# Another order of loads, fills and units at both ends of a cross-attention layer, with exponents over two banks in the last group

## The chip, the cores and the metric

One core of one Trainium2 chip runs the whole kernel. The metric is device time in microseconds (us) from start to end of one execution. The engines are named as in the profile: PE (TensorE; PEld is its weight load), DVE (VectorE), ACT (ScalarE), POOL (GpSimd) and SP (SyncE, which here only starts transfers).

## The reference, cut to what matters

A perceiver layer: 64 queries attend to 6272 context rows with 16 heads. Each head has two sub-heads of 4 dimensions, and the second softmax is subtracted from the first. A self-attention over the 64 rows and a mixture of experts follow.

```python
q = query @ qw.T + qb            # 64 x 128
k = key @ kw.T + kb              # 6272 x 128
v = value @ vw.T + vb
a1 = softmax(q1 k1^T / sqrt(4));  a2 = softmax(q2 k2^T / sqrt(4))
attn_output = (a1 - lam * a2) @ v * (1 - LAMBDA_INIT)
output = attn_output @ out_proj_weight.T + out_proj_bias
# then: layer norms, self-attention with relative bias (16 heads), router, 8 experts, top 2
```

## The kernel before, in words

The kernel is written by hand with semaphores: each engine has its own list of instructions and runs it in order, so an instruction that waits holds up everything behind it on its engine. Two heads make a group, so there are 8 groups (0 to 7).

**Fill.** The context is loaded transposed (`ctxT`, 128 x 6272) in chunks. A key unit (`k0` to `k13`) is one PE product of 448 context rows with the scaled key weights `wk16` (L1025). ACT writes the high half of an even unit (L869) and DVE the low half (L965, written below as "the low half of k6"); for odd units ACT makes a full copy (L874) and POOL splits it (L792, L794). SP then copies the halves into the stacked key tile `kst`. A value unit (`v0` to `v9`, L1034) projects 512 context rows, and ACT saves it (L861). The queries are projected in two parts: `q0` is group 0 (in bank 0), `q1` the seven others (in bank 7, the bank that `acc` names). The bias `bq` reaches their banks first, by four products with `pick` (L1133).

**First pass.** To find each row's maximum, a piece `m` (L1065) is a pair of products of 448 keys on PE, and DVE reduces it (L953). There are two buffers, so piece n waits until piece n-2 is reduced. A group has 14 pieces. After the 14th, DVE writes the negated maximum (L958), which `max_row` on PE adds to the queries (L1079, L1081).

**Second pass.** Each group has 13 pairs of ring entries (banks). PE writes the logits of a pair (L1097, 8 products), ACT takes the exponents, one instruction for each bank (L894), and PE multiplies them by the values into bank 7 (L1113). A group's sums are saved by ACT (L900) and added up by PE (L402). While group g is in its second pass, the pieces of group g+1 are in the first. Group 7 has no first pass beside it.

The list `ORDER` fixes the fill by hand, and `UNITS_AT` and `VALUES_AT` say after which pair of a group how many pieces and how many value products are issued. `BIAS_AT` is the pair of group 7 behind which PE computes the table of relative biases (L1194), and `SUMS_AT_ROW` and `SUMS_AT` place the sums L402. After group 7 comes the tail, a chain of small steps through self-attention, router and experts.

## Time and profile before

| | |
|---|---|
| median of 3 runs | 189.81 us (189.28 to 190.19) |
| the profiled execution's own time | 190.49 us |
| its span, first to last instruction | 188.4 us |
| PE busy | 177.3 us (94%) |
| DVE busy | 144.7 us (77%) |
| ACT busy | 134.1 us (71%) |
| POOL busy | 85.9 us (46%) |

The span is the part of the profiled execution in which instructions ran; 2.1 us lie around it. Busy shares are means over stages with different limits, so each stage has to be read by itself.

### The profile page before, as it was taken

The page shows a single profiled execution, that of the slowest core. Times are in us where ns is not written, and L with a number is a line of the kernel's source. Part 1 is how long each engine was busy: PE and PEld are TensorE (multiplying, and loading weights), DVE is VectorE, ACT ScalarE, POOL GpSimd, SP SyncE. Part 2 cuts the span into 40 slices and gives each one's busy share as a digit, 9 for nine tenths or more (in the row PEclk, how much of TensorE's full clock was granted, in tenths as well). Part 3 has the DMA queues.
Part 4 walks back from the last instruction along what each step waited for, and adds up shares of the span by engine and source line. Part 5 has one row for each costly group of instructions (what it writes and reads, how often), then busy time and mean ns, then how long its engine had stood idle before and what let it go on. Part 6 is the DMA issues. An engine that isn't in the chain of part 4 may idle for free.

```text
span 188.4 us, 5689 instructions
## 1 busy us (share of the span) xinstructions
PE 177.3 (94%) x2474; PEld 91.4 (48%) x2474; DVE 144.7 (77%) x204; ACT 134.1 (71%) x272; POOL 85.9 (46%) x79
## 2 busy tenths in 40 slices
PE   7899999999899999999999999999998988997993
PEld 2344467663344344344344335335334334674892
DVE  6468888888999999999999999999992010464382
ACT  3266553497769989998997997997999996032230
POOL 6466369302899999899999990000000000101000
PEclk9999999999999999999999999999999999799999
DMA  6987767585125315336235003100000020000000
GB/s 190 415 276 221 205 210 231 182 275 170 68 74 211 115 56 174 113 114 201 85 115 170 3 5 104 70 0 3 0 3 3 1 60 0 0 3 2 3 3 7
DMA packets 7432, 19.52 MB, mean 104 GB/s; under 512 B 2032, under 2 KB 4592, under 8 KB 7024
## 3 DMA queue, kind: packets, MB, share of 16 engines
q1 hardware_dynamic: 5888, 13.79, 22.4%
q0 software_dynamic: 1232, 4.46, 7.4%
q10 hardware_dynamic: 288, 0.92, 1.5%
q8 instruction: 19, 0.31, 0.7%
q14 instruction: 5, 0.04, 0.1%
HBM read 15.11 MB, written 3.25 MB: 97 GB/s over the span
## 4 chain that ended last, share of the span: by engine, by line
PE 76%; ACT 7%; issue 6%; DVE 6%; DMA 2%; POOLq 0%; POOL 0%; DVEq 0%
PE acc L1113 25%; PE ring L1097 15%; PE p L1065 11%; ACT probs L894 6%; PE ring L1025 6%; DVE mx L953 4%; PE ring L1034 3%; PE acc L1034 3%; DMA wa<-a_in 2%; PE p L429 2%; PE acc L402 2%; PE p L530 1%; PE ring L1081 1%; PE p L1025 1%; ACT vall L861 1%
## 5 line engine op out<-in xcount | busy, mean ns | idle before, releaser
L953 DVE TENSOR_REDUCE mx<-p 128x2 f32<-128x896 f32 x112 | 118.0, 1089 | 3.9 <-PE p L1065 3.3
L894 ACT ACTIVATE probs<-ring 128x512 f32<-128x512 f32 (+1 forms) x197 | 102.1, 572 | 10.3 <-PE ring L1097 9.3
L1113 PE MATMUL acc<-probs,vall 128*18 128x256 f32 x768 | 59.8, 385 | 1.5 <-ACT accs L900 0.5
L1097 PE MATMUL ring<-qmax,kst 64*128 64x128 f16 x743 | 42.4, 219 | 1.1 <-ACT probs L894 0.4
L1097 PEld LDWEIGHTS ring<-qmax,kst 64*128 64x128 f16 x743 | 24.1, 94 | 38.4 <-ACT probs L894 32.4
L1065 PE MATMUL p<-kst,qraw 64*128 64x448 f16 x224 | 41.0, 351 | 0.8 <-DVE mx L953 0.7
L597 POOL TENSOR_TENSOR rstd<-veps,power 64x1 f32<-64x1 f32 x3 | 1.7, 557 | 62.1 <-DVE veps L605 59.6
L822 POOL TENSOR_SCALAR ctxT<-ctxT 128x1024 f32<-128x1024 f32 (+1 forms) x9 | 23.6, 2624 | 3.7 <-DMA ctxT<-w_in 3.1
L1113 PEld LDWEIGHTS acc<-probs,vall 128*18 128x18 f32 x768 | 13.3, 96 | 21.5 <-ACT probs L894 16.9
L1065 PEld LDWEIGHTS p<-kst,qraw 64*128 64x128 f16 x224 | 12.2, 94 | 6.6 <-issue 3.0
L1025 PE MATMUL ring<-ctxT,wk 128*128 128x448 f32 x24 | 11.6, 578 | 0.0
L814 POOL DMA_DIRECT2D ctxT<-w_in x9 | 5.6, 620 | 10.5 <-ACT vall L861 8.4
L826 POOL TENSOR_TENSOR kparts<-ctxT,kparts 128x1024 f16<-128x1024 f32 (+1 forms) x5 | 9.7, 1943 | 0.4
L869 ACT ACTIVATE kparts<-ring,bk 128x448 f16<-128x448 f32 x6 | 3.8, 634 | 7.7 <-PE ring L1025 7.6
L826 POOL TENSOR_TENSOR ctxT<-ctxT 128x1024 f16<-128x1024 f32 x4 | 8.5, 2135 | 0.3
L792 POOL CAST kparts<-accs 128x448 f16<-128x448 f32 x7 | 3.9, 563 | 8.2 <-ACT accs L874 8.2
L965 DVE SCALAR_TENSOR_TENSOR kparts<-ring,bk,kparts 128x448 f16<-128x448 f32 x6 | 4.1, 681 | 4.6 <-ACT kparts L869 4.6
L1034 PE MATMUL acc<-wa,ctxT 128*128 128x128 f32 x50 | 7.2, 285 | 0.3 <-ACT vall L861 0.3
L794 POOL TENSOR_TENSOR kparts<-accs,kparts 128x448 f16<-128x448 f32 x7 | 7.2, 1034 | 0.6
L1034 PEld LDWEIGHTS acc<-wa,ctxT 128*128 128x128 f32 x50 | 6.3, 191 | 2.3 <-issue 1.4
L1034 PE MATMUL ring<-wa,ctxT 128*128 128x128 f32 x48 | 6.8, 286 | 0.0
L1034 PEld LDWEIGHTS ring<-wa,ctxT 128*128 128x128 f32 x48 | 5.9, 191 | 1.4 <-issue 1.4
(212 smaller groups left out, 174.3 us busy)
## 6 DMA issues: line engine op xcount, KB each, us to landing
kst<-key_parts SPq DMA_DIRECT2D x12, 392.0 KB, 3.9
ctxT<-w_in POOLq DMA_DIRECT2D x8, 512.0 KB, 4.2
key_parts<-kparts SPq DMA_DIRECT2D x7, 448.0 KB, 3.2
ctxT<-ctx_in SPq DMA_DIRECT2D x5, 448.0 KB, 7.6
ctxT<-ctx_in ACTq DMA_DIRECT2D x2, 448.0 KB, 5.1
kst<-kparts SPq DMA_DIRECT2D x14, 56.0 KB, 2.7
wb<-b_in SPq DMA_DIRECT2D x1, 614.5 KB, 7.1
kst<-key_parts SPq DMA_DIRECT2D x2, 224.0 KB, 3.1
```

The costliest lines, as they stand in the source:

```text
L794: nc.gpsimd.tensor_tensor(kparts[:, 1, k], kf[:, n % 2, :], kparts[:, 0, k], ALU.subtract).then_inc(klo_odd, 1)
L814: pool.dma_start(stage[:, n % 2, 0:k1 - k0], (w1_in, w2_in)[p][:, k0:k1]).then_inc(w_in[n % 2], 16)
L822: nc.gpsimd.tensor_scalar(w, w, WSCALE, None, ALU.mult).then_inc(w_scaled, 1)
L826: nc.gpsimd.tensor_tensor(part[:, 1, k0:k1], w, part[:, 0, k0:k1], ALU.subtract).then_inc(w_split, 1)
L894: nc.scalar.activation(probs[:, q % PROBS, s, 0:n, :], bank(RING_BANK[e])[:, 0:n * COLS].rearrange("p (i n) -> p i n", n=COLS), ACT.Exp, s ...
L953: nc.vector.tensor_reduce(mx[:, g % 2, :, u], p1[:, n % 2, :, 0:UK], AX.X, ALU.max).then_inc(p1_empty, 1)
L965: nc.vector.scalar_tensor_tensor(out=kparts[:, 1, UK * u:UK * u + UK], in0=bank(UNIT_BANK[UNITS.index(("k", u))])[:, 0:UK], scalar=bk16[:, ...
L1025: pe.matmul(bank(UNIT_BANK[i])[:, 0:UK], wk16[:, :], ctxT[:, UK * u:UK * u + UK], start=True, stop=True).then_inc(unit_full, 1)
L1034: last = pe.matmul(dst[:, P * t:P * t + P], ctxT[:, k:k + P], a_("wv"), start=True, stop=True)
L1065: last = pe.matmul(p1[:, n % 2, s, 0:UK], qraw[tile(s), g, :], kst[tile(s), g % KBUF, UK * u:UK * u + UK], start=True, stop=True)
L1097: return pe.matmul(bank(RING_BANK[entry(g, p, s)])[:, COLS * i:COLS * i + COLS], kst[tile(s), g % KBUF, P * t:P * t + P], qmax[tile(s), g ...
L1113: last = pe.matmul(sums_ps[row:row + 2 * VW, :, :], vall[:, t, g, :], probs[:, q % PROBS, :, i, :], start=(t < 4), stop=(t >= KT - 5), ski ...
```

## The change

- **Loads.** The key weights and their bias come in a transfer of their own ahead of the rest of the constants, and the first context chunk in halves (three context transfers on ACT's queue instead of two). DVE scales the key weights before it touches the input `x`.
- **Query bias.** Two small products put the permuted bias into 8 columns of bank 0, and DVE scales it (`bq16`). For `q0` the bias is added inside the two DVE steps that were there. For `q1` there is a new DVE instruction that adds it in place in bank 7, ahead of ACT's `qlow`. `mlow16` goes.
- **Order of the fill.** A new list, in which most pieces of the first pass come in twos, `q1` follows `k6`, and a step `q2` stands for DVE's split of the queries behind `m0`. POOL permutes the query weights after its first key unit instead of before it, and sets the constant rows of group 0's stacked keys; DVE sets those of group 1.
- **Last group.** Group 7 uses six banks in twos (0 and 1, 2 and 3, 4 and 5), and one ACT instruction takes the exponents of a whole pair (1024 elements a partition). Value products are issued in twos behind every second pair, the first two behind pair 1 and behind the relative-bias product, which moves from pair 4 to pair 1. Two sums stand in the group instead of one, and group 1 has one less at its end.

```diff
-BIAS_AT = 4
-SUMS_AT_ROW = (1, 2, 3, 4, 5, 6)
-SUMS_AT = (11,)
+BIAS_AT = 1
+SUMS_AT_ROW = (2, 3, 4, 5, 6)
+SUMS_AT = (5, 9)
-    "k0 k1 x k2 q0 k3 q1 k4 k5 k6 m0 k7 m1 k8 v0 m2 k9 m3 k10 v1 m4 k11 m5 k12 v2 m6 k13 m7 v3 "
-    "m8 v4 m9 v5 m10 v6 m11 v7 m12 v8 m13 v9 m14 m15").split()]
+    "k0 x k1 k2 q0 k3 k4 k5 k6 q1 k7 m0 q2 m1 k8 v0 k9 m2 m3 k10 v1 m4 m5 k11 k12 v2 m6 k13 m7 v3 v4 m8 "
+    "m9 v5 m10 v6 m11 v7 m12 v8 m13 v9 m14 m15").split()]
...
-A_COLS = dict(x=D, ident=P, bk=1, bq=GROUPS, maskq=4, wk=D, wv=D, wq=GROUPS * STK)
+A_COLS = dict(wk=D, bk=1, x=D, ident=P, bq=GROUPS, maskq=4, wv=D, wq=GROUPS * STK)
...
-            for s0, s1, s in ((0, A_WV, a_in_s), (A_WQ, A_N, wq_in)):
+            for s0, s1, s in ((0, A_X, wk_in), (A_X, A_WV, a_in_s), (A_WQ, A_N, wq_in)):
...
+                if n == WQP_AFTER:
+                    pool.wait_ge(wq_in, 16)
+                    for g in range(1, GROUPS):
...
-            for c in range(2):
+            for c in range(3):
                 load_context(act, c)
...
+            def wide_exponents(g, p):
+                q = PAIRS * g + p
+                n = len(tiles_of(p))
+                e = entry(g, p, 1)
+                b = RING_BANK[e] - 1
+                src = p1[:, b // 2, :, 0:n * COLS] if b < 4 else ring[:, b - 4:b - 2, 0:n * COLS]
+                act.wait_ge(ring_full, e + 1)
+                nc.scalar.activation(probs[:, q % PROBS, :, 0:n, :], src.rearrange("p s (i n) -> p s i n", n=COLS),
+                                     ACT.Exp, scale=SUB ** -0.5 / MSCALE).then_inc(ring_read, 2)
...
                 elif (kind, u) == ("q", 1):
+                    dve.wait_ge(q_ps, 2)
+                    nc.vector.tensor_tensor(q_psum(1, GROUPS), q_psum(1, GROUPS),
+                                            bq16[:, 1:GROUPS].unsqueeze(2).to_broadcast([P, GROUPS - 1, T]),
+                                            ALU.add).then_inc(q_biased, 1)
+                elif (kind, u) == ("q", 2):
                     dve.wait_ge(q_low, 1)
                     split_queries(1, GROUPS, q_part)
...
             pe.wait_ge(pick_done, 1)
-            for g0, g1 in ((0, 1), (1, GROUPS)):
-                for s in range(2):
-                    pe.matmul(q_psum(g0, g1)[rows(s), :, :], pick[:, KROWS * s:KROWS * s + KROWS],
-                              a_("bq")[:, g0:g1].unsqueeze(2).to_broadcast([P, g1 - g0, T]),
-                              start=False, stop=False, skip_group_check=True)
+            for s in range(2):
+                last = pe.matmul(bias_ps[rows(s), :], pick[:, KROWS * s:KROWS * s + KROWS], a_("bq"),
+                                 start=False, stop=True, skip_group_check=True)
+            last.then_inc(bq_ps, 1)
             pe.wait_ge(wk_done, 2)
...
-                        pe.wait_ge(p1_empty, U * GROUPS)
+                        pe.wait_ge(ring_read, LAST_SLOT)
                         pe.wait_ge(d_in_s, 16)
-                        pe.matmul(bank(1)[0:H, 0:2 * T - 1], d_("table", 32), d_("onehot", 32),
+                        pe.matmul(bank(6)[0:H, 0:2 * T - 1], d_("table", 32), d_("onehot", 32),
```

What moves on the engines shows at three places. The first is the start of the fill on PE. Before, from the bias products to the key unit behind `x`:

```order
L1133 MATMUL p<-wa,pick 32x64 [waits permutation_done]
L1133 MATMUL p<-wa,pick 32x64
L1133 MATMUL acc<-wa,pick 32x448 x2
L1025 MATMUL ring<-ctxT,wk 128x448 [waits ctx_loaded0,wk_scaled]
L1025 MATMUL ring<-ctxT,wk 128x448 [waits ctx_loaded0]
L1148 MATMUL p<-wa,xn 128x64 [waits xn_done]
L1025 MATMUL ring<-ctxT,wk 128x448 [waits ctx_loaded1]
L1042 MATMUL p<-xnT,sexp 32x64 [waits xnT_done,wq0_permuted]
```

After, the same stretch (lines have other numbers; L1166 is the bias product, L1059 a key unit, L1181 the step `x`, L1076 a query product):

```order
L1166 MATMUL p<-wa,pick 32x8 [waits permutation_done]
L1166 MATMUL p<-wa,pick 32x8
L1059 MATMUL ring<-ctxT,wk 128x448 [waits ctx_loaded0,wk_scaled]
L1181 MATMUL p<-wa,xn 128x64 [waits xn_done]
L1059 MATMUL ring<-ctxT,wk 128x448 [waits ctx_loaded1]
L1059 MATMUL ring<-ctxT,wk 128x448 [waits ctx_loaded2]
L1076 MATMUL p<-xnT,sexp 32x64 [waits q_bias_scaled,xnT_done,wq0_permuted]
L1076 MATMUL p<-xnT,sexp 32x64
```

The four bias products become two of 8 columns, both key units still stand behind the wait on the permutation, and `x` moves ahead of the second unit.

The second place is on PE from the last key unit ahead of `m0` to the value unit `v0` (L1065 before and L1099 after are pieces `m`, L1034 and L1068 value units). Before:

```order
L1025 MATMUL ring<-ctxT,wk 128x448 [waits ctx_loaded3,keys_out_of_psum]
L1065 MATMUL p<-kst,qraw 128x448 [waits queries0_done,keys0_stacked0]
L1065 MATMUL p<-kst,qraw 128x448
L1025 MATMUL ring<-ctxT,wk 128x448 [waits ctx_loaded3,keys_low_part_even]
L1065 MATMUL p<-kst,qraw 128x448 [waits keys_low_part_even,keys_out_of_psum]
L1065 MATMUL p<-kst,qraw 128x448
L1025 MATMUL ring<-ctxT,wk 128x448 [waits ctx_loaded4,keys_out_of_psum]
L1034 MATMUL acc<-wa,ctxT 128x128 [waits wv_loaded,queries_parts]
L1034 MATMUL acc<-wa,ctxT 128x128 x3
```

After:

```order
L1059 MATMUL ring<-ctxT,wk 128x448 [waits ctx_loaded4,keys_out_of_psum]
L1076 MATMUL acc<-xnT,sexp 32x64 [waits wq_permuted]
L1076 MATMUL acc<-xnT,sexp 32x64 x13
L1059 MATMUL ring<-ctxT,wk 128x448 [waits keys_low_part_even]
L1099 MATMUL p<-kst,qraw 128x448 [waits queries0_done,keys0_stacked0]
L1099 MATMUL p<-kst,qraw 128x448
L1099 MATMUL p<-kst,qraw 128x448 [waits keys_low_part_even,keys_out_of_psum]
L1099 MATMUL p<-kst,qraw 128x448
L1059 MATMUL ring<-ctxT,wk 128x448 [waits ctx_loaded5,keys_out_of_psum]
L1068 MATMUL acc<-wa,ctxT 128x128 [waits wv_loaded,queries_parts]
L1068 MATMUL acc<-wa,ctxT 128x128 x3
```

`q1` now stands one key unit ahead of `m0`, `m0` and `m1` stand together, and `v0` still waits for the split queries (`queries_parts`). On DVE, that split stood ahead of all pieces before:

```order
L947 SCALAR_TENSOR_TENSOR qpart<-acc,qlow 128x448 [waits queries_low_part]
L990 CAST ident<-wa 128x128
L991 TENSOR_SCALAR ident_m<-wa 128x128
L965 SCALAR_TENSOR_TENSOR kparts<-p,bk,kparts 128x448 [waits keys_out_of_psum]
L965 SCALAR_TENSOR_TENSOR kparts<-ring,bk,kparts 128x448 [waits keys_out_of_psum]
L953 TENSOR_REDUCE mx<-p 128x2 [waits pass1_full] x2
```

After, the low half of `k6` (L991), the new bias step (L1017) and the reduction of `m0` (L979) stand ahead of it:

```order
L991 SCALAR_TENSOR_TENSOR kparts<-ring,bk,kparts 128x448 [waits keys_out_of_psum]
L1017 TENSOR_TENSOR acc<-acc,bq 128x448 [waits q_in_psum]
L979 TENSOR_REDUCE mx<-p 128x2 [waits pass1_full]
L973 TENSOR_TENSOR qpart<-acc,qlow 128x448 [waits queries_low_part]
L1023 CAST ident<-wa 128x128
L1024 TENSOR_SCALAR ident_m<-wa 128x128
L979 TENSOR_REDUCE mx<-p 128x2 [waits pass1_full]
L991 SCALAR_TENSOR_TENSOR kparts<-ring,bk,kparts 128x448 [waits keys_out_of_psum]
L979 TENSOR_REDUCE mx<-p 128x2 [waits pass1_full] x2
```

The third place is the start of the last group. ACT before, from the last exponents of group 6 (L894) past the save of its sums (L900):

```order
L894 ACTIVATE probs<-ring 128x128 [waits ring_entry_full] x2
L894 ACTIVATE probs<-p 128x512 [waits ring_entry_full] x2
L900 COPY accs<-acc 128x256 [waits probs_used]
L894 ACTIVATE probs<-ring 128x512 [waits ring_entry_full] x3
L894 ACTIVATE probs<-p 128x512 [waits ring_entry_full] x2
```

After:

```order
L919 ACTIVATE probs<-ring 128x128 [waits ring_entry_full] x2
L910 ACTIVATE probs<-p 128x1024 [waits ring_entry_full]
L925 COPY accs<-acc 128x256 [waits probs_used]
L910 ACTIVATE probs<-p 128x1024 [waits ring_entry_full]
L910 ACTIVATE probs<-ring 128x1024 [waits ring_entry_full]
L910 ACTIVATE probs<-p 128x1024 [waits ring_entry_full] x2
```

Each pair of 512 becomes one of 1024, and the save keeps its place behind pair 0. PE after, from pair 1's last logits (L1131) over the relative-bias product (L1228) to the last value products of group 6 (L1147, L1154), for which the save waits:

```order
L1131 MATMUL p<-qmax,kst 128x128
L1131 MATMUL p<-qmax,kst 128x128 [waits pass1_reduced]
L1131 MATMUL p<-qmax,kst 128x128 x5
L1228 MATMUL ring<-wd 16x127 [waits d_loaded,ring_entry_read]
L1147 MATMUL acc<-probs,vall 18x256 [waits ring_entry_read,b_loaded]
L1147 MATMUL acc<-probs,vall 18x256 x3
L1154 MATMUL acc<-probs,vall 18x64 [waits ring_entry_read]
L1154 MATMUL acc<-probs,vall 18x64 x3
```

Before, these value products stood right behind pair 0's logits, and the relative-bias product behind pair 4's.

## Rows read from the trace of the kernel before

**Rows 1.** The page: busy time and share of the engines.

```profile
PE 177.3 (94%) x2474; PEld 91.4 (48%) x2474; DVE 144.7 (77%) x204; ACT 134.1 (71%) x272; POOL 85.9 (46%) x79
```

**Rows 2.** Stages: length; busy PE, PEld, DVE, ACT, POOL; granted clock; DMA share, GB/s.

```profile
7.22:36.25 29.03, 29.02 (x175) 17.00 (x174) 21.65 (x31) 15.17 (x25) 18.62 (x26) 1.00 0.74 234
36.25:52.70 16.45, 14.83 (x211) 7.58 (x210) 14.56 (x14) 12.94 (x27) 6.39 (x5) 1.00 0.51 169
52.70:141.90 89.20, 88.50 (x1428) 39.05 (x1424) 88.94 (x91) 82.35 (x168) 55.97 (x39) 1.00 0.26 85
...
144.65:157.84 13.19, 11.83 (x200) 5.02 (x192) 0.90 (x5) 12.99 (x27) 0.00 (x0) 1.00 0.10 23
```

**Rows 3.** Timeline of DVE, 27 to 142 us: start, length, what.

```profile
46.60 6.08 DVE L953 TENSOR_REDUCE mx<-p 128x2 f32<-128x896 f32 x6 [0.42 <-PE p L1065]
...
127.05 14.73 DVE L953 TENSOR_REDUCE mx<-p 128x2 f32<-128x896 f32 x14
```

**Rows 4.** Timeline of all engines, the start of the fill.

```profile
5.40 0.28 DVE L927 BATCH_NORM_STATS2 stats<-wa 64x6 f32<-64x128 f32 x1 [0.96 <-DMA wa<-a_in]
...
6.00 0.18 DVE L933 COPY pick<-wa 128x64 f32<-128x64 f32 x1
...
6.37 0.92 PE L1133 MATMUL acc<-wa,pick 128*32 128x448 f32 x4
...
7.22 1.77 PE L1025 MATMUL ring<-ctxT,wk 128*128 128x448 f32 x4
...
12.36 0.64 ACT L881 ACTIVATE qlow<-acc,mlow 128x448 f16<-128x448 f32 x1 [0.28 <-PE acc L1042]
...
13.03 0.62 DVE L947 SCALAR_TENSOR_TENSOR qpart<-acc,qlow 128x448 f16<-128x448 f32 x1 [0.72 <-ACT qlow L881]
```

**Rows 5.** Transfers from 3 to 4 us: queue, packets, MB, share.

```profile
q10 hardware_dynamic: 78, 0.27, 66.8%
q1 hardware_dynamic: 80, 0.12, 32.4%
```

**Rows 6.** Timeline of PE, pitches within the fill.

```profile
14.99 1.02 PE L1025 MATMUL ring<-ctxT,wk 128*128 128x448 f32 x2
15.95 0.36 PE L1065 MATMUL p<-kst,qraw 64*128 64x448 f16 x2
16.24 1.02 PE L1025 MATMUL ring<-ctxT,wk 128*128 128x448 f32 x2
17.09 1.05 PE L1034 MATMUL acc<-wa,ctxT 128*128 128x128 f32 x8
18.08 0.36 PE L1065 MATMUL p<-kst,qraw 64*128 64x448 f16 x2
...
35.77 0.55 PE L1065 MATMUL p<-kst,qraw 64*128 64x448 f16 x4
```

**Rows 7.** ACT's groups by form: busy us, mean ns.

```profile
L894 ACT ACTIVATE probs<-ring 128x512 f32<-128x512 f32 x182 | 98.7, 596 | 5.2 <-PE ring L1097 4.4
...
L894 ACT ACTIVATE probs<-ring 128x128 f32<-128x128 f32 x15 | 3.4, 275 | 5.1 <-PE ring L1097 4.9 <-PE p L1097 0.2
```

**Rows 8.** Timeline, start and end of the last group.

```profile
144.32 0.45 ACT L894 ACTIVATE probs<-ring 128x128 f32<-128x128 f32 x2 [0.46 <-PE ring L1097]
144.44 0.63 PE L1113 MATMUL acc<-probs,vall 128*18 128x256 f32 x8
144.65 1.09 ACT L894 ACTIVATE probs<-p 128x512 f32<-128x512 f32 x2
...
145.11 0.51 PE L1097 MATMUL ring<-qmax,kst 64*128 64x128 f16 x10
145.60 0.40 ACT L900 COPY accs<-acc 128x256 f32<-128x256 f32 x1
...
149.06 0.39 PE L1194 MATMUL p<-wd 32*16 32x127 f32 x2
...
156.76 1.08 ACT L894 ACTIVATE probs<-ring 128x512 f32<-128x512 f32 x2
```

**Rows 9.** A window of the tail, columns as in Rows 2.

```profile
163.50:165.00 1.50, 1.50 (x13) 1.08 (x11) 0.59 (x2) 0.00 (x0) 0.00 (x0) 0.50 0.00 0
```

More of the change, by code:

```diff
@@ L82 @@
     UNIT_BANK.append(min(allowed, key=lambda b: max([m for m in range(n) if UNIT_BANK[m] == b], default=-1)))
+CTX_PIECES = ((0, 1), (1, 2)) + tuple((u, u + 2) for u in range(2, U, 2))
+WQP_AFTER = 0
 WARM = 8
@@ L1155, in _ @@
                     project_queries(*((0, 1), (1, GROUPS))[u])
-                else:
+                elif kind == "m":
                     pass1(u)
@@ L1179, in _ @@
                         logits(g, p, 0, i)
[L1180 removed]
+                    if 0 < g < GROUPS - 1 and p == CAUGHT_UP:
                         next_values(1)
```

80 lines of the change are left out of this document (46 added, 34 removed).

## The prediction

> **What bounds the kernel now.** I read the windows by stage first, then the timelines of the stages that the change touches. The engines' busy times alone [rows 1] put PE first, but the stages differ [rows 2].
>
> - *Fill, 7.22 to 36.25 us.* PE is busy for 29.02 of 29.03 us, DVE for 21.65. The order of instructions on PE sets the end.
> - *Middle, 52.70 to 141.90 us.* DVE is busy for 88.94 of 89.20 us: 14 reductions run in 14.73 us without a gap, and the stretch from 46.60 us already has 6 in 6.08 us [rows 3]. PE is nearly as full. A reduction costs 1.05 us and the change removes none. What it can do is start this row of reductions earlier.
> - *Last group, 144.65 to 157.84 us.* ACT is busy for 12.99 of 13.19 us, PE for 11.83, DVE for 0.90. ACT bounds it.
> - *Tail.* A chain of small steps that the change leaves alone. An earlier end of the last group moves all of it.
>
> So the change can gain in two places, and a gain in the fill arrives at the end only if it lasts until DVE's unbroken row starts. Between 36.25 and 52.70 us PE and ACT hand work to each other over L1097, L894 and the late value units, all of it behind `max_row`, and DVE has some 1.9 us of idle time there (14.56 busy of 16.45). This whole stretch moves with the end of the fill, so I count a gain there in full.
>
> **Start of the fill.** The key weights come first, but the first key unit still stands behind the bias products on PE, and these wait for `pick`, which DVE makes out of the second transfer. Arrival, statistics and `pick` take from 5.40 to 6.18 us [rows 4], and in the new order nothing of this chain is shorter: `bk16` filled a gap and `wk16` came behind. What goes is the product of 448 columns at 6.37 us, behind which the first key unit starts at 7.22 us. With 8 columns the unit starts at about 6.45: **0.75 us gained**, if the transfer lands when it did.
>
> I don't think that it does. From 3 to 4 us the two queues moved 80 packets (q1, SP's) and 78 (q10, ACT's): they alternate by packets, not by bytes [rows 5]. Before, the 128 rows of 1588 bytes alternated with context rows of 3584. By 3 us some 24 had gone (an estimate: at this rate the q1 packets up to 5.38 us leave about that), so 104 remained at 5172 bytes a couple: 0.54 MB, or 1.4 us at the 0.39 MB of that microsecond. Now 128 rows of 516 bytes and 128 of 1072 must pass, the first 256 context packets being 1792 bytes. Worked out in the same way (104 couples of 2308 bytes, some 54 of 2864, 74 of 4656) that is 0.74 MB, 1.9 us. The constants land some 0.4 us later (bounds: 0, since the bytes up to there are the same, and 1.4, if twice the packets took twice the time). I take 0.4, and the first key unit starts **0.35 us earlier** than before.
>
> On such alternation the Trainium skill says (DMA: Bandwidth & Descriptors, the paragraph on arbitration) that each DMA engine takes turns between queues a packet at a time. The 80 and 78 packets agree. By that rule the small first packets cost the constants their place; if engines shared by bytes, the 0.4 us would be nothing.
>
> **Order of the fill.** A key unit ahead of another projection takes 0.85 us of PE, ahead of a piece 0.96; a piece ahead of a projection takes 0.29, and a second piece behind a first only 0.19 (four matmuls in 0.55 us against two in 0.36) [rows 6]. Each piece that moves next to another thus saves (0.29 - 0.19) + (0.96 - 0.85) = 0.2 us. There were 15 separate places and now there are 11: **0.8 us gained**.
>
> Against it stands a new wait at `v0`. It needs bank 7, so the split of the queries. Count from the end of `q1` on PE. `v0` is due after k7, m0, m1, k8: 0.96 + 0.19 + 0.29 + 0.85 = 2.3 us. DVE first has the low half of k6 (0.68 us as at L965, until about 0.7), then the new addition, which no row shows; its nearest is the split at L947, the same 448 elements out of bank 7, 0.62 us [rows 4] (bounds 0.62, and 0.68 for a step with two inputs at L965): until 1.35. ACT's `qlow` (0.64) ends at 2.05. But DVE has taken up m0's reduction by then, at 1.35, and is in it until 2.43. The split follows until 3.1. `v0` starts 0.85 us late (bounds: 0 if DVE is ahead, 1.1 if k6 comes late). **0.85 us lost.** Behind `v0` on PE is everything else of the fill, so the loss is whole. Together the order gives 0.8 - 0.85, about nothing, and the fill ends **0.4 us earlier**.
>
> The rest of the fill I cost at nothing. POOL's seven copies (1.37 us) now come behind its first key unit and end about 0.4 us ahead of `q1`; if this cover were gone, `q1` would wait by the difference. SP's transfers of stacked keys have about 0.7 us in hand ahead of m0 and more later. The third context transfer on ACT's queue delays only its table load. The sum that leaves group 1 (L402) stood where DVE is the bound.
>
> **Last group.** Exponents of 512 elements take 596 ns and of 128 take 275: 0.836 ns an element and 168 ns fixed [rows 7]. One of 1024 would take 1.03 us. Back to back, two of 512 take 1.08 us from first start to last end [rows 8], so 1.06 from pair to pair with an overlap of some 0.065; a wide one then comes every 0.965. No row shows ACT reading two banks at once; the bounds are 0.86 (no fixed part) and 1.06 (no gain), and I take 0.965, by the slope. Eleven of them behind pair 0: **1.05 us gained**, and 0.1 in pair 0 and the last.
>
> Against it: the relative-bias product now stands ahead of group 6's last value products and waits for both small exponents, 144.32 to 144.77. Before, these value products started at 144.44, and PE was through them by 145.11, well before ACT ended pair 0 and began the save at 145.60 [rows 8]. Now: wait until 144.85, product 0.39, value products 0.56 and 0.35 (their pitches), end at about 146.1. The save starts at 146.1 instead of 145.60, while pair 0 ends a little earlier. **0.5 us lost.** Everything of ACT is queued behind the save. From there on PE has some 0.9 us a pair against ACT's 0.965, and three pairs of banks: I see no further wait. Net **0.65 us gained**.
>
> **Sum.** 0.4 + 0.65 = 1.05 us. The profiled execution (span 188.4, own time 190.49) would take 189.44; it is 0.68 above the median of 189.81. On that median the forecast is **188.7 us**. A measurement of this kernel tells about 0.5% from no change, 0.95 us: the forecast lies just at this line.
>
> **The rivals.**
> 1. *The constants land in time and the wait at v0 is short.* For it: the bytes ahead are the same. Then the start gives 0.75 and the wait costs 0.4, the fill 1.15, the sum 1.8: 188.0. Chance 0.24.
> 2. *The last group gives nothing.* PE would have to be as full as ACT: 0.9 against 0.965 is near, and two sums of some 0.35 are added. If each wide exponent had to wait 0.06 us for its two banks, the 0.65 are gone: 189.4. Chance 0.14.
> 3. *The fill gives nothing*, its start 0.1 and a wait of 1.1 at v0: 0.65 remains, 189.15. Chance 0.14.
> 4. *Slower: an exponent over two banks costs more than two.* At 1.2 us each, 12 of them lose 1.7 us instead of gaining 1.15; with the 0.5 lost at the save and the 0.4 of the fill that is 1.8 slower, 191.6. At 1.05 us each the whole change is worth nothing, and from 1.13 it is slower by over 0.5%. Against it: DVE reads 896 elements over two banks at 1.05 us without a seam. Chance 0.07.
> 5. *Slower: PE's clock falls in the last group*, since its work comes in twos with pauses between. In the tail the granted clock was 0.50, the lower level of 1.2 GHz, from 163.50 to 165 us [rows 9], behind the waits around the end of the last group; in the last group itself it was 1.00 with PE busy 11.83 of 13.19. A fall for some 3 us there would double PE's 0.9 us a pair, 3 pairs by 0.85: 2.5 lost, 190.2. Chance 0.05. The Trainium skill warns of such pauses between groups of matmuls that cycle through banks (TensorE: Matmul & The Clock Gate, the section on psum-queue depth-cycling); no row of the last group shows it so far.
>
> **How the numbers follow.** The forecast has 0.36, in itself 188.3 to 189.1, and some 0.24 of this beyond the line of 0.5%. With rival 1 and a part of the others, faster 0.52. The same: 0.12 of the forecast, most of 2 and 3, 0.35. Slower: 4, 5 and a rest of the same kind, 0.13. The range is 187.6 (rival 1 with its bounds) to 189.9; it leaves out about 0.2.
>
> **What would show it.** After: the first key unit between 6.5 and 7.0 us; the statistics on DVE at about 5.8; a wait of `v0` on the split of some 0.85 us; the last negated maximum at 141.4 instead of 141.8; wide exponents of 1.03 us; a save of group 6's sums 1.5 us behind the start of pair 0 instead of 0.95. I am wrong if DVE's row of reductions gets gaps, if the wide exponents take over 1.06 us, or if PE waits between the twos.

## The result, and the profile after

The changed kernel takes **187.25 us** (median of 4 runs, 187.15 to 188.29), the kernel before 190.00 in the same comparison (4 runs, 189.28 to 190.65): ratio 0.9866, 95% interval 0.9827 to 0.9905. It is faster, as forecast, but by 2.75 us instead of 1.05, and below the forecast's range. The profiled execution took 187.15 us with a span of 184.9. Here and below, medians are over all executions of a kernel, and ratios leave out the few that a slower state of the chip made over 1.5% longer than the fastest.

First the page of the changed kernel, with engines' busy times; it answers to [rows 1].

```profile
PE 174.0 (94%) x2470; PEld 90.7 (49%) x2470; DVE 145.6 (79%) x205; ACT 132.6 (72%) x259; POOL 85.7 (46%) x79
```

Only PE has clearly less to do, 3.3 us. Where the time went shows in the windows by stage (columns as in [rows 2]): fill, hand-over, middle, and pair 0's exponents to the last save of sums.

```profile
5.91:35.18 29.27, 28.59 (x177) 17.03 (x174) 23.19 (x34) 15.07 (x25) 18.83 (x27) 1.00 0.76 248
35.18:51.62 16.44, 14.82 (x211) 7.56 (x209) 14.56 (x14) 12.93 (x27) 6.53 (x5) 1.00 0.57 186
51.62:140.60 88.98, 88.25 (x1420) 38.64 (x1420) 88.72 (x90) 82.36 (x168) 55.82 (x39) 1.00 0.26 86
143.44:156.14 12.70, 12.00 (x216) 6.06 (x212) 0.90 (x5) 11.96 (x17) 0.00 (x0) 1.00 0.11 24
```

The fill did not get shorter: 29.27 us against 29.03 [rows 2]. It starts and ends earlier. Hand-over and middle kept their length within 0.22 us. These are the timelines of DVE and PE at the start and around `v0`; they answer to [rows 4].

```profile
4.86 0.28 DVE L955 BATCH_NORM_STATS2 stats<-wa 64x6 f32<-64x128 f32 x1 [0.29 <-DMA wa<-a_in]
5.46 0.17 DVE L960 COPY pick<-wa 128x64 f32<-128x64 f32 x1
...
13.83 0.62 DVE L1017 TENSOR_TENSOR acc<-acc,bq 128x448 f32<-128x448 f32 x1
14.71 1.09 DVE L979 TENSOR_REDUCE mx<-p 128x2 f32<-128x896 f32 x1 [0.26 <-PE p L1099]
15.72 0.61 DVE L973 TENSOR_TENSOR qpart<-acc,qlow 128x448 f16<-128x448 f32 x1
```

```profile
5.69 0.28 PE L1166 MATMUL p<-wa,pick 128*32 128x8 f32 x4
5.91 1.24 PE L1059 MATMUL ring<-ctxT,wk 128*128 128x448 f32 x2
...
16.39 1.16 PE L1068 MATMUL acc<-wa,ctxT 128*128 128x128 f32 x8 [0.58 <-DVE qpart L973]
```

The constants came 0.54 us earlier than before (statistics at 4.86 against 5.40), where I had them 0.4 later. The first key unit starts at 5.91, 1.31 us earlier. `v0` waits exactly as described, for a split that stands behind m0's reduction, but 0.58 us.

DVE's row of reductions moves with the end of the fill and stays without gaps (timeline of DVE, to [rows 3]).

```profile
45.52 6.08 DVE L979 TENSOR_REDUCE mx<-p 128x2 f32<-128x896 f32 x6 [0.42 <-PE p L1099]
...
125.84 14.73 DVE L979 TENSOR_REDUCE mx<-p 128x2 f32<-128x896 f32 x14
140.61 0.18 DVE L984 TENSOR_REDUCE negmax<-mx 128x2 f32<-128x28 f32 x1
```

The last group on ACT, to [rows 8]:

```profile
143.44 1.03 ACT L910 ACTIVATE probs<-p 128x1024 f32<-128x1024 f32 x1
144.73 0.37 ACT L925 COPY accs<-acc 128x256 f32<-128x256 f32 x1 [0.26 <-PE acc L1154]
145.00 1.03 ACT L910 ACTIVATE probs<-p 128x1024 f32<-128x1024 f32 x1
...
146.82 1.96 ACT L910 ACTIVATE probs<-p 128x1024 f32<-128x1024 f32 x2
148.63 1.07 ACT L910 ACTIVATE probs<-ring 128x1024 f32<-128x1024 f32 x1
...
156.14 0.37 ACT L925 COPY accs<-acc 128x256 f32<-128x256 f32 x1 [0.43 <-PE acc L1154]
```

A wide exponent takes 1.03 us, as worked out, but comes every 0.907 (145.00 to 148.63 for four), not 0.965. The row at 146.82 is two of them. The save starts 1.29 us behind pair 0, against 0.95 before and 1.5 forecast. From pair 0 to the last save of sums (156.14) it is 12.70 us. Before it was 14.24, from 144.65 [rows 8] to the last save:

```profile
158.89 0.37 ACT L900 COPY accs<-acc 128x256 f32<-128x256 f32 x1 [0.43 <-PE acc L1120]
```

**A third piece is not the change's.** From the last save to the end of the span it is 28.76 us, and was 29.51. The windows of 162 to 165 us, in the kernel before first and then in the changed one:

```profile
162.00:163.00 1.00, 1.00 (x4) 0.79 (x5) 0.56 (x3) 0.26 (x1) 0.23 (x1) 0.60 0.00 0
164.00:165.00 1.00, 1.00 (x9) 0.60 (x6) 0.29 (x1) 0.00 (x0) 0.00 (x0) 0.50 0.00 0
```

```profile
162.00:163.00 1.00, 1.00 (x13) 0.89 (x12) 0.55 (x2) 0.55 (x3) 0.00 (x0) 1.00 0.00 0
164.00:165.00 1.00, 1.00 (x13) 0.75 (x13) 0.93 (x3) 0.33 (x1) 0.00 (x0) 1.00 0.08 16
```

In the profiled execution of before the granted clock fell in the tail to 0.50, the 1.2 GHz level, for some 3 us; in the profiled one of after it did not. The 0.75 is the price of that: over the 15 profiled executions of this study, the stretch from the last save to the end of the span is 29.46 to 29.52 us in the three with such a fall (before, e5, e13) and 28.7 to 28.8 in the twelve without. It happens to either kernel: the run of the changed kernel with a mean granted clock of 0.991 took 188.29 us, those at 0.997 or 0.998 took 187.15 to 187.3. So the spans differ by 1.20 (last negated maximum, 141.81 to 140.61) + 1.54 (last group) + 0.75 (clock) = 3.5 us, and the first two, 2.74, are the change's. The medians differ by 2.75, but so close an agreement is luck. The medians mix executions with and without the fall, and the end of the fill alone varies by 0.8 us between executions of kernels that are alike up to there (35.03 to 35.84, the last section). With a mean granted clock of 0.996 or more, the changed kernel's three executions have a median of 187.20 and eleven of the kernel before, in the comparison of the first experiments, 189.71: 2.5 us.

### The profile page after: what moved, and what is told of

Read it like the earlier page. It is cut to its first block, busy times and chain, and to the rows that moved or that the text cites. A ratio compares the mean times of both kernels' runs of the same rounds, so it can differ in the third digit from the quotient of the medians.

```text
span 184.9 us, 5679 instructions
## 1 busy us (share of the span) xinstructions
PE 174.0 (94%) x2470; PEld 90.7 (49%) x2470; DVE 145.6 (79%) x205; ACT 132.6 (72%) x259; POOL 85.7 (46%) x79
## 4 chain that ended last, share of the span: by engine, by line
PE 78%; DVE 9%; issue 6%; ACT 5%; POOLq 0%; POOL 0%; DVEq 0%
PE acc L1147 26%; PE ring L1131 15%; PE p L1099 11%; DVE mx L979 6%; PE ring L1059 4%; PE acc L1068 3%; PE ring L1068 3%; ACT probs L919 2%; PE p L441 2%; PE p L1161 2%; PE acc L414 2%; ACT probs L910 1%; PE p L542 1%; PE ring L1115 1%; PE p L1059 1%
## 5 line engine op out<-in xcount | busy, mean ns | idle before, releaser
L979 DVE TENSOR_REDUCE mx<-p 128x2 f32<-128x896 f32 x112 | 117.6, 1089 | 4.1 <-PE p L1099 3.6
L919 ACT ACTIVATE probs<-ring 128x512 f32<-128x512 f32 (+1 forms) x182 | 94.0, 571 | 9.7 <-PE ring L1131 9.0
L1147 PE MATMUL acc<-probs,vall 128*18 128x256 f32 x768 | 59.0, 385 | 0.7 <-ACT probs L910 0.4
L1099 PE MATMUL p<-kst,qraw 64*128 64x448 f16 x224 | 40.5, 351 | 0.9 <-DVE mx L979 0.7
L1131 PE MATMUL ring<-qmax,kst 64*128 64x128 f16 x718 | 40.2, 219 | 1.1 <-ACT probs L919 0.4
L1131 PEld LDWEIGHTS ring<-qmax,kst 64*128 64x128 f16 x718 | 23.0, 94 | 36.4 <-ACT probs L919 30.3
L1147 PEld LDWEIGHTS acc<-probs,vall 128*18 128x18 f32 x768 | 13.7, 96 | 21.3 <-ACT probs L919 14.3
L1099 PEld LDWEIGHTS p<-kst,qraw 64*128 64x128 f16 x224 | 12.0, 94 | 5.9 <-DVE mx L979 2.2
L1059 PE MATMUL ring<-ctxT,wk 128*128 128x448 f32 x24 | 11.4, 579 | 0.0
L910 ACT ACTIVATE probs<-p 128x1024 f32<-128x1024 f32 (+1 forms) x9 | 8.4, 991 | 0.1
L1068 PE MATMUL acc<-wa,ctxT 128*128 128x128 f32 x50 | 7.3, 287 | 0.9 <-DVE qpart L973 0.6
L1068 PEld LDWEIGHTS acc<-wa,ctxT 128*128 128x128 f32 x50 | 6.2, 191 | 3.4 <-DVE qpart L973 1.3
L991 DVE SCALAR_TENSOR_TENSOR kparts<-ring,bk,kparts 128x448 f16<-128x448 f32 x6 | 4.1, 678 | 3.3 <-ACT kparts L884 3.3
L1068 PE MATMUL ring<-wa,ctxT 128*128 128x128 f32 x48 | 6.6, 283 | 0.0
```

The source lines that it names most:

```text
L910: nc.scalar.activation(probs[:, q % PROBS, :, 0:n, :], src.rearrange("p s (i n) -> p s i n", n=COLS), ACT.Exp, scale=SUB ** -0.5 / MSCALE) ...
L919: nc.scalar.activation(probs[:, q % PROBS, s, 0:n, :], bank(RING_BANK[e])[:, 0:n * COLS].rearrange("p (i n) -> p i n", n=COLS), ACT.Exp, s ...
L979: nc.vector.tensor_reduce(mx[:, g % 2, :, u], p1[:, n % 2, :, 0:UK], AX.X, ALU.max).then_inc(p1_empty, 1)
L1059: pe.matmul(bank(UNIT_BANK[i])[:, 0:UK], wk16[:, :], ctxT[:, UK * u:UK * u + UK], start=True, stop=True).then_inc(unit_full, 1)
L1068: last = pe.matmul(dst[:, P * t:P * t + P], ctxT[:, k:k + P], a_("wv"), start=True, stop=True)
L1099: last = pe.matmul(p1[:, n % 2, s, 0:UK], qraw[tile(s), g, :], kst[tile(s), g % KBUF, UK * u:UK * u + UK], start=True, stop=True)
```

## The experiments

All are written as edits of the changed kernel; ratios are to the kernel before, run beside them; the kernel before was run anew in each comparison, so a small difference between ratios of two comparisons means little. "Stretch" is the time from pair 0's exponents to the last save of sums in the profiled execution (before 14.24, after 12.70), "end of fill" the start of `max_row(0)` on PE (before 36.25, after 35.18).

### Which end gave the time: e1_oldlast, e2_newlast

e1 takes the last group of before: its tables, five banks, narrow exponents, the bias product behind pair 4. e2 is the kernel before with the new last group alone.

```diff
-BIAS_AT = 1                      # e1; e2 is the same edit reversed in the kernel before
+BIAS_AT = 4
...
-             (0, 2, 0, 2, 0, 2, 0, 2, 0, 2, 0, 2))
+             (2, 0, 1, 1, 1, 1, 1, 1, 1, 1, 1, 0))
...
-                    (wide_exponents if g == GROUPS - 1 else exponents)(g, p)
+                    exponents(g, p)
```

> The changed kernel with the last group as before (narrow exponents, five banks, old places of value products, sums and bias product). Theory A (the profile after: the last group gives 1.5 us, the start 1.2 us, the rest is the clock in the tail): 1.5 us longer than the changed kernel, about 0.993 of the time before. Rival B (the last group gives only the 0.65 us of my prediction and the rest of the 1.5 is chance of that execution): 0.6 us longer than the changed kernel, about 0.989. In the profile the stretch from pair 0's first exponents to the last save should be 14.2 us by A.

> The kernel before with the new last group alone. Theory A: the stretch from pair 0's first exponents to the last save is 12.7 us instead of 14.2, and the time is 1.5 us shorter, ratio about 0.992, with the start of the fill at 7.2 us as before. Rival B: 0.6 us shorter, 0.997. If the clock in the tail goes with the timing of the last group, it also drops or not here: A's number is without that, 0.75 us either way.

Measured: e1 188.89 us, ratio 0.9944 (0.9918 to 0.9969); e2 187.91, ratio 0.9892 (0.9865 to 0.9919), stretch 12.70, as in the changed kernel. e1 is where theory A puts it (0.993), and e2 gained somewhat more than A's 0.992. The last group is worth about twice the fill. Both ends are real, and additive within the noise: 0.9944 x 0.9892 = 0.9837, inside the interval of the whole change, near its lower end.

### The loads: e3_onewa, e4_ctxwhole

e3 brings key weights and constants in one transfer again; e4 brings the first context chunk whole.

```diff
-for s0, s1, s in ((0, A_X, wk_in), (A_X, A_WV, a_in_s), (A_WQ, A_N, wq_in)):   # e3
+for s0, s1, s in ((0, A_WV, a_in_s), (A_WQ, A_N, wq_in)):
-CTX_PIECES = ((0, 1), (1, 2)) + tuple((u, u + 2) for u in range(2, U, 2))      # e4
+CTX_PIECES = tuple((u, u + 2) for u in range(0, U, 2))
```

> The changed kernel with the key weights and the other first constants in one transfer again (198.5 KB), the context still in halves. Theory P (the queues alternate by packets, so what counts is how many packets stand ahead and how small the context's are): 128 packets instead of 256 ahead, the constants land at 4.6 to 4.9 us, the first key unit stays near 5.95 us because PE's warm-up products end at 5.67, the time is that of the changed kernel. Rival Q (the smaller transfer lands earlier because it is small): the constants land at 5.4 again, the first key unit starts at 6.45, 0.5 us longer than the changed kernel.

> The changed kernel with the first context chunk in one transfer (rows of 3584 bytes), the key weights still apart. Theory P: 256 packets of the constants alternate with packets twice as large, the constants land at 5.5 to 5.9 us, the first key unit starts at 6.6 to 6.9, 0.7 to 1.0 us longer than the changed kernel. Rival Q: the constants land at 4.8 as in the changed kernel and the time is the same.

Measured: e3 187.12 us, ratio 0.9837 (0.9814 to 0.9861). e4 188.88, ratio 0.9904 (0.9871 to 0.9936); the nine of its twelve executions that count in the ratio have a median of 187.73. That is 0.5 us behind the changed kernel, and by the ratios it is 0.7, so theory P's 0.7 to 1.0 in time is not clearly met. The timelines of DVE, e3 first, then e4:

```profile
4.79 0.28 DVE L954 BATCH_NORM_STATS2 stats<-wa 64x6 f32<-64x128 f32 x1
```

```profile
5.66 0.28 DVE L955 BATCH_NORM_STATS2 stats<-wa 64x6 f32<-64x128 f32 x1 [1.08 <-DMA wa<-a_in]
```

With one transfer the statistics start as early as with two, so the separate transfer of the key weights gives nothing. With the whole chunk they wait 1.08 us, until 5.66: then the late constants that I forecast are there (5.8), and worse than before. The halves of the context carry the early start: in all twelve profiled executions that have them the statistics start between 4.49 and 4.90, and the first key unit between 5.47 and 5.95; in e4 it is 6.65. How much of that reaches the end of the fill is less sure: it ends at 35.81 in e4 and at 35.03 to 35.84 in the seven executions with the changed loads and order. Some of these wait up to 0.81 us for the third piece of context and lose again what they had gained.

The count of packets says why. From 2 to 3 and from 3 to 4 us in the changed kernel (to [rows 5]):

```profile
q10 hardware_dynamic: 121, 0.20, 57.6%
q1 hardware_dynamic: 115, 0.06, 23.9%
...
q10 hardware_dynamic: 142, 0.23, 66.6%
q1 hardware_dynamic: 141, 0.12, 38.8%
```

And from 2 to 3 us in the kernel before:

```profile
q10 hardware_dynamic: 34, 0.12, 53.3%
q1 hardware_dynamic: 24, 0.04, 9.9%
```

The queues do alternate by packets (142 and 141). That is what the Trainium skill says (DMA: Bandwidth & Descriptors, the paragraph on arbitration), and the rows agree. But from 2 to 3 us they already moved 115 of q1's packets, where the kernel before moved 24, and I had kept the 24 in my sum. Small packets pass faster, and by 4 us all 256 ahead of the statistics are through. e4, with the large context packets beside the small ones, lies between: 74 of q1's from 2 to 3 us, and 190 of the 256 by 4 us. The rule holds, but it gives no rate, and the rate decided.

### The order of the fill: e6_oldorder, e7_q2first

e6 has the list and POOL's order of before; e7 puts the split of the queries ahead of m0.

```diff
-    "... k3 k4 k5 k6 q1 k7 m0 q2 m1 k8 v0 k9 m2 m3 k10 v1 ..."   # after
+    "... k3 q1 q2 k4 k5 k6 m0 k7 m1 k8 v0 m2 k9 m3 k10 v1 ..."   # e6: the list of before
+    "... k3 k4 k5 k6 q1 k7 q2 m0 m1 k8 v0 k9 m2 m3 k10 v1 ..."   # e7
```

> The changed kernel with the fill's list of before (query split ahead of all pieces, POOL's copies first, pieces apart), new loads and new last group kept. Theory N (my sum: pairs of pieces gain 0.8 us, the new wait at v0 costs 0.6 to 0.85): the fill ends within 0.3 us of the changed kernel's 35.18 us, and the time is the same within 0.3. Rival O (the new order was what brought the fill forward): it ends 0.8 us or more later, near 36.0. A third way: it ends 0.2 to 0.5 earlier, since the profile after puts 1.3 us of gain at the first key unit and only 1.07 at the end of the fill; then the new order costs something.

> The changed kernel with DVE's split of the queries ahead of m0's reduction instead of behind it. Theory D (v0 waits because the split stands behind that reduction): the wait of 0.58 us at v0 goes, and the fill ends 0.3 to 0.6 us earlier, 187.2 becomes 186.8. Rival C (the chain bias, qlow on ACT, split is what is late, and m0's reduction only fills its gap): DVE idles for qlow, m0 and m1 are reduced later, v0 waits 0.1 to 0.2 us less at most, and the fill ends no earlier because m2 or m3 then waits for DVE.

Measured: e6 187.61 us, ratio 0.9874 (0.9839 to 0.991), end of fill 35.91. e7 186.85, ratio 0.9837 (0.9796 to 0.9878), end 35.48. PE's longest wait in the fill of e6 (the other is 0.15 us for stacked keys), then DVE and PE in e7:

```profile
8.64 1.02 PE L1064 MATMUL ring<-ctxT,wk 128*128 128x448 f32 x2 [0.97 <-DMA ctxT<-ctx_in]
```

```profile
15.51 0.62 DVE L973 TENSOR_TENSOR qpart<-acc,qlow 128x448 f16<-128x448 f32 x1 [0.70 <-ACT qlow L896]
...
18.82 0.36 PE L1099 MATMUL p<-kst,qraw 64*128 64x448 f16 x2 [0.42 <-DVE mx L979]
```

From first key unit to end of fill, e6 takes 35.91 - 5.69 = 30.22 us, without its two waits 29.10; before it was 29.03. The changed kernel takes 29.27, less 0.58 of waiting and 0.22 by which its first key unit was slow (the product of `x` starts at 7.08, 1.17 us behind it; in e3 and e4 it is 0.95), so 28.47. The order itself saves 29.10 - 28.47 = 0.6 us; I had 0.8. With its new wait it saves nothing, which is theory N. That e6 ends its fill 0.73 us behind the changed kernel, between N and O, is the 0.97 us for the context, a wait that belongs to the execution more than to the order: e1 and e10, with the new order, have 0.60 and 0.81 of it, the changed kernel's execution none.

e7 shows that the wait at `v0` can't simply be moved: it is gone, but DVE stands idle 0.70 us for `qlow`, reductions come later, and PE pays 0.42 us for a buffer, as rival C has it. Its first key unit was slow by 0.68 us (7.44 - 5.81 against 0.95). Without that the fill takes 35.48 - 5.81 - 0.68 = 28.99 us, against 29.27 - 0.22 = 29.05 in the changed kernel: no gain. The ratios of e6 and e7 and of the changed kernel have intervals that meet, so this rests on the traces.

### The last group: e5_narrow, e9_narrow_ones, e10_wide_ones, e13_twos_only, e8_saveearly

Three things changed there together: value products in twos, a sixth bank, wide exponents. e5 takes the wide exponents away. e9 and e10 issue the value products one pair at a time, with narrow and with wide exponents. e13 keeps the twos alone, with narrow exponents and five banks. e8 moves group 6's last value products ahead of pair 1 and the bias product behind pair 3, with all else as changed. The two sums keep their new places in all of them. (Not printed here: e13 also takes back the table of banks.)

```diff
-                    (wide_exponents if g == GROUPS - 1 else exponents)(g, p)
+                    exponents(g, p)                                # e5, e9, e13
...
-             (0, 2, 0, 2, 0, 2, 0, 2, 0, 2, 0, 2))
+             (2, 0, 1, 1, 1, 1, 1, 1, 1, 1, 1, 0))                  # e9, e10
+             (2, 0, 0, 2, 0, 2, 0, 2, 0, 2, 0, 2))                  # e8, e13
...
-BIAS_AT = 1
+BIAS_AT = 3                                                        # e8, e9, e10, e13
...
-                    if 0 < g < GROUPS - 1 and p == CAUGHT_UP:
+                    if g > 0 and p == CAUGHT_UP:                   # e9, e10
                         next_values(1)
```

> The changed kernel with one exponent instruction for each bank in the last group; banks, value products in twos, sums and bias product stay as changed. Theory W (the gain is the wide instruction: 0.907 us from one to the next against 1.08 for two narrow ones): from pair 1's first exponents to the end of pair 11's it takes 12.0 us instead of 10.3, as in the kernel before, and the time is 1.7 us longer than the changed kernel's, near 189 us. Rival S (the gain is the schedule in twos, which takes waits off ACT): it takes about 11 us, and the time is at most 0.8 us longer.

> The changed kernel with two things of its last group as in the kernel before: two exponent instructions of 512 columns a pair, and the value products of one pair behind each pair (two behind pair 0), the bias product behind pair 3. The six PSUM banks of the changed last group stay. The run with narrow exponents alone had pairs 0.957 us apart and 13.39 us from pair 0 to the last save of sums; the kernel before 1.06 and 14.24. Theory B (the banks: with six of them ScalarE and TensorE stop waiting for each other in step): pairs 0.95 to 0.97 apart, 13.3 to 13.6 us for the stretch, ratio to the kernel before 0.989 to 0.992. Theory T (the twos: fewer changes between logits and value products let TensorE deliver sooner): pairs 1.04 to 1.07 apart, 14.1 to 14.4 us, ratio 0.993 to 0.996.

> The changed kernel with its wide exponents and six banks, but the value products of one pair behind each pair and the bias product behind pair 3. Theory B (banks): TensorE needs some 0.85 us a pair either way and ScalarE 0.907, so the pitch stays 0.90 to 0.92 us and the stretch from pair 0 to the last save of sums 12.6 to 12.9 us, ratio 0.985 to 0.988. Theory T (twos): a wide instruction takes both banks of a pair at once, and with the value products between every two pairs TensorE hands them over late: 0.96 to 1.06 us a pair, 13.4 to 14.3 us, ratio 0.990 to 0.996.

> The best kernel (value products of group 6 ahead of pair 1, bias product behind pair 3, then value products two pairs at a time) with narrow exponents and with the five PSUM banks of the kernel before in the last group: of the changed last group the order of the value products alone. Measured so far from pair 0's exponents to the last save: narrow and single 14.43 us with six banks, 14.24 with five in the kernel before; narrow and in twos with six banks 13.39, of which the early save of this kernel should take 0.36. Theory O (the order alone lets TensorE finish sooner, the sixth bank gives nothing): 13.0 to 13.2 us, ratio to the kernel before 0.985 to 0.988. Theory N (twos need the sixth bank, since TensorE must run two whole pairs of logits ahead): TensorE waits for a bank in every two, 13.7 to 14.3 us, ratio 0.990 to 0.994.

> The changed kernel with group 6's last two value products right behind pair 0's logits in the last group (as before) and the relative-bias product behind pair 3 instead of pair 1. Theory: ACT's wait of 0.26 us ahead of the save of group 6's sums goes, pair 1 of the exponents starts 1.25 us behind pair 0 instead of 1.56, and the time is 0.25 to 0.35 us shorter than the changed kernel's (about 186.9). Rival: PE then comes to the logits of pair 1 later and ACT waits for them instead; no change.

| kernel | value products | banks | exponents | save | stretch | ratio (95%) |
|---|---|---|---|---|---|---|
| before | one by one | 5 | narrow | early | 14.24 | |
| e9 | one by one | 6 | narrow | early | 14.43 | 0.9978 (0.9957 to 0.9999) |
| e10 | one by one | 6 | wide | early | 14.40 | 0.9963 (0.9946 to 0.9981) |
| e13 | in twos | 5 | narrow | early | 13.09 | 0.9888 (0.9841 to 0.9935) |
| e5 | in twos | 6 | narrow | late | 13.39 | 0.9899 (0.9855 to 0.9943) |
| after | in twos | 6 | wide | late | 12.70 | 0.9866 (0.9827 to 0.9905) |
| e8 | in twos | 6 | wide | early | 12.34 | 0.9819 (0.9785 to 0.9853) |

The twos give 14.24 - 13.09 = 1.15 us. (e13 also has the new places of sums and bias product; e9 has them too and gains nothing by them.) The wide exponents give 13.39 - 12.70 = 0.69 on top of them, and nothing without them (14.40 against 14.43). The late save costs 12.70 - 12.34 = 0.36. The sixth bank gives nothing measurable by itself; the wide exponents are written for it, each reading one of three pairs of banks, and were not run with five.

e5 is its rival S: 10.98 us from pair 1's first exponents to the end of pair 11's, and 0.77 us longer than the changed kernel. e9 and e10 are theory T, but slower than it had them: the stretches lie 0.03 and 0.1 above what T gave, the ratios 0.0018 and 0.0003 above. e13 is theory O by its stretch, and just outside by its ratio (0.988 was the limit). e8's stretch is 0.36 us shorter, about what it was given (0.25 to 0.35); its time is 0.59 us shorter, and no trace shows where the other 0.2 is. e13 from pair 0 to the last save, on ACT:

```profile
143.75 1.09 ACT L917 ACTIVATE probs<-p 128x512 f32<-128x512 f32 x2
...
156.84 0.37 ACT L923 COPY accs<-acc 128x256 f32<-128x256 f32 x1 [0.52 <-PE acc L1152]
```

Why the twos matter is in the timeline of PE, here of e10 (one by one) and then of the changed kernel:

```profile
148.31 0.40 PE L1131 MATMUL p<-qmax,kst 64*128 64x128 f16 x8
148.64 0.63 PE L1147 MATMUL acc<-probs,vall 128*18 128x256 f32 x8
149.20 0.40 PE L1131 MATMUL ring<-qmax,kst 64*128 64x128 f16 x8
...
152.24 0.63 PE L1147 MATMUL acc<-probs,vall 128*18 128x256 f32 x8 [0.32 <-ACT probs L910]
```

```profile
147.87 1.06 PE L1147 MATMUL acc<-probs,vall 128*18 128x256 f32 x16
148.86 0.62 PE L1131 MATMUL p<-qmax,kst 64*128 64x128 f16 x16
149.42 1.06 PE L1147 MATMUL acc<-probs,vall 128*18 128x256 f32 x16
```

One by one, a pair costs PE 0.33 + 0.56 = 0.89 us (148.31 to 149.20). In twos it costs (0.99 + 0.56)/2 = 0.78. The products are the same: each change between logits (64*128) and value products (128*18) costs some time, and there are half as many. The Trainium skill states such a cost (TensorEngine Tiling (Array Packing), Key Properties: "Changing tiling mode (not just tile) drains the TensorE"); the 0.11 us a pair agrees with it, though no run here isolates the drain. With two sums of 0.54 us in eleven pairs, PE's own work is some 0.99 us a pair one by one and 0.88 in twos (an estimate from these rows): one by one it is above the 0.907 of the wide exponents, in twos below.

The rest is hand-over. ACT's side in e10:

```profile
148.84 1.02 ACT L910 ACTIVATE probs<-p 128x1024 f32<-128x1024 f32 x1 [0.31 <-PE p L1131]
...
151.17 1.94 ACT L910 ACTIVATE probs<-p 128x1024 f32<-128x1024 f32 x2 [0.29 <-PE p L1131]
```

ACT waits for logits every second pair or so, and PE for exponents (the 0.32 above). From the start of pair 1's exponents to the end of pair 11's e10 takes 12.37 us, in which PE is busy 11.32 and ACT 10.85: neither is full. In the changed kernel the same eleven pairs take 10.28, with ACT busy 10.28 and PE 9.78. In twos the value products also stand two and three pairs behind the logits on PE, one by one only one pair behind. Whether the fewer changes or this longer lead takes the waits away is not separated: no run issues the value products one by one with the longer lead.

What ACT can do with narrow exponents shows in e5, pairs 3 to 5:

```profile
146.76 2.11 ACT L919 ACTIVATE probs<-p 128x512 f32<-128x512 f32 x4
148.67 1.18 ACT L919 ACTIVATE probs<-ring 128x512 f32<-128x512 f32 x2
```

Four exponents in 1.91 us, 0.478 each, although the records are as long as before or longer. So the 1.06 us a pair that I read as ACT's own was not. The rows had the sign of it: two exponents of 0.596 us that take 1.08 together [rows 7, 8] start 0.48 apart, while the next pair starts 1.06 behind, thus 0.58 behind the second exponent, when its record is all but over. Within a pair the records overlap by 0.11 us, from pair to pair by 0.02, and the page counts both as busy.

### Two more steps from e8: e11_save_onewa, e12_save_warm7

e11 is e8 with the one transfer of e3; e12 is e8 with seven warm-up products.

```diff
-WARM = 8
+WARM = 7      # e12
```

> The best kernel so far (value products of group 6 saved ahead of pair 1, bias product behind pair 3: 0.982 of the kernel before) with key weights and constants in one transfer. Theory P (the separate transfer of the key weights gives nothing): first key product within 0.1 us of 5.8, end of the fill 35.0 to 35.7, ratio 0.981 to 0.984. Rival (the wait for the third piece of context, 0.46 us in the other run with one transfer, moves the end of the fill by 0.3 to 0.5 us): ratio 0.984 to 0.987.

> The best kernel so far with seven instead of eight warm-up products on TensorE. In the changed kernel the constants are ready at 5.46 (pick) and TensorE takes its first bias product at 5.69, right behind its own warm-up. Theory W (the warm-up bounds the start): the bias product starts at 5.45 to 5.55, the first key product at 5.6 to 5.7 instead of 5.8, and the end of the fill comes 0.1 to 0.2 us earlier if nothing later absorbs it. Rival (context and clock): the second piece of context, or a clock that rises later because of the shorter warm-up, takes it back: the second key product takes longer, the end of the fill stays within 0.1 us, ratio 0.981 to 0.984, as before.

Measured: e11 187.18 us, ratio 0.9859 (0.9837 to 0.9881); e12 186.99, ratio 0.9851 (0.9831 to 0.9871). Neither gains over e8 (186.66). PE in e11 and then in e12:

```profile
4.28 0.38 PE L1162 MATMUL p<-warm 128*128 128x512 f16 x1
4.49 0.38 PE L1162 MATMUL acc<-warm 128*128 128x512 f16 x1
5.36 0.23 PE L1165 MATMUL p<-wa,pick 128*32 128x8 f32 x4 [0.49 <-DVE pick L959]
...
8.58 1.02 PE L1058 MATMUL ring<-ctxT,wk 128*128 128x448 f32 x2 [0.88 <-DMA ctxT<-ctx_in]
```

```profile
5.65 0.23 PE L1166 MATMUL p<-wa,pick 128*32 128x8 f32 x4 [0.62 <-DVE pick L960]
```

e11 starts its first key unit at 5.53 and then waits 0.88 us for the third piece of context; its fill ends at 35.69. The ratio is in the rival's range, but the cause that the rival names is not shown: with two transfers e10 waits 0.81 us for the same piece, and e8's own fill ends at 35.64. The intervals of e11's and e8's ratios meet, so whether one transfer costs time stays open. e12's ratio lies above the range that was given (0.981 to 0.984), and its interval meets e8's too. In its execution the bias product starts at 5.65 behind a shorter warm-up, 0.04 earlier than in the changed kernel (5.69): `pick` set it in both. But `pick` was late there (5.42), and in e8's execution it was not:

```profile
5.08 0.18 DVE L960 COPY pick<-wa 128x64 f32<-128x64 f32 x1
5.60 0.28 PE L1166 MATMUL p<-wa,pick 128*32 128x8 f32 x4
```

There the bias product came 0.52 us behind `pick`, when the warm-up was over, instead of 0.23. So theory W is not settled: e12's execution did not have the early constants in which a shorter warm-up could show.

e8 is the fastest kernel of the study, 186.66 us (186.47 to 186.82): all its 5 runs lie below all 4 of the changed kernel (from 187.15), though the two were not run side by side, and the intervals of their ratios meet. The last group is 0.36 us shorter in its trace.

## Why the prediction was right or wrong

- **Start of the fill: direction of the loads wrong.** "The constants land some 0.4 us later" is the step that failed, and in it the 24 packets taken over from before. They landed 0.54 earlier. With the 0.75 for the shorter product, which was right (from the start of `pick` to the first key unit 6.00 to 7.22 before [rows 4], 5.46 to 5.91 now, 0.77 less), the first key unit came 1.31 us earlier instead of 0.35. The byte sum also had a slip: 1.9 - 1.4 us is 0.5, not 0.4.
- **Order of the fill: right in mechanism and nearly in size.** 0.6 saved for 0.8; the wait at `v0` 0.58 for 0.85, in all eleven profiled executions with the new place of the split. The terms give 3.1 - 2.3 = 0.8, so 0.05 was a slip; measured, the split ends 2.9 us behind `q1` (16.33 against 13.43) and `v0` was due at 2.4 (15.81). Not foreseen: the first key unit ran 0.22 us slow. Against the 29.03 of before, 0.56 - 0.58 - 0.22 = -0.24: the 29.27.
- **End of the fill and its way to the end: right.** 1.07 us earlier at `max_row`, 1.08 at DVE's row of reductions, 1.20 at the last maximum (one group's 14 reductions took 14.59 instead of 14.73 us). A gain before the middle arrives in full. That it is 1.07 is partly luck: the seven executions alike up to there end the fill 0.4 to 1.2 us ahead of the kernel before.
- **Last group: "ACT bounds it" failed.** This was the costlier step. ACT was busy 12.99 of 13.19 us, and I took its pitch of 1.06 as its own. It can do 0.957 (e5). ACT and PE held each other up, PE at 0.89 us a pair plus sums, and the change of order, for which I had no term at all, gave 1.15 of the 1.54 us.
- **Wide exponents: sized 1.05, worth 0.69.** From pair 1 to pair 11, ten pitches, it is 9.15 us against 9.66 in e5, which is 0.51; most of the rest is behind the last exponents, 0.81 us to the save of sums against 0.97. Without the twos they gave nothing, a condition that the prediction did not have. An estimate from the Trainium skill's figures (ScalarE: Activation LUTs, What ACT_TABLE_LOAD costs) gives 0.519 us for a narrow and 0.946 for a wide exponent back to back (186 ns + 0.833 ns an element - 93 ns); the runs show 0.478 and 0.907, and the measurement decides.
- **The save: 0.5 forecast, 0.36 measured**, with the cause as told. Undoing it gives e8.
- **Rivals.** 1 was nearest in outcome, but by another way: the constants came early, not in time, and `v0` did wait. 2 and 3 fall by e2 and e1, though 2 had the right doubt: PE was nearer to its limit than the 0.9 us a pair said. 4 falls (1.03 us over two banks, no seam). 5 falls for the last group: the granted clock there is 1.00 in every run profiled. (Its own sum was wrong: 188.7 and 2.5 lost is 191.2, not 190.2.) The pauses of the Trainium skill's section on psum-queue depth-cycling (TensorE: Matmul & The Clock Gate) cost no clock here.
- **The range** missed because its bounds were put around the gains that I had terms for.

## What to carry to other kernels

- An engine busy 98% of a stretch is not thereby its bound. Where its records only touch, it may still be waiting in step with a neighbour; where it has work piled up they overlap. Before you believe a pitch, look for such a place, or change the order so that there is one.
- Where PE alternates between two shapes of product, try each in twos if the buffers allow: it was the largest part here. The wider instruction on the consumer paid only after that.
- When packets of two queues alternate, work out rates for the new packet sizes anew. A rate or count from the old trace doesn't carry over.
